# Graph network, four edge passes: batch rows read one batch ahead, and carries between tiles joined by masks in place of two scans

**Profile.** The page is one execution under the profiler, slowest core; times in us unless marked ns, Lnnn a source line. Parts: engine busy times, 40 slices in busy tenths (PEclk is TensorE's granted clock), DMA queues, the critical chain, the costliest instruction groups (busy, mean ns, idle before and its releaser), DMA issues. The chain is left out here.

```text
span 5194.5 us, 86274 instructions
## 1 busy us (share of the span) xinstructions
PE 3675.7 (71%) x13832; PEld 2593.6 (50%) x13833; DVE 3420.4 (66%) x9751; ACT 1930.0 (37%) x5438; POOL 3302.8 (64%) x3432
## 2 busy tenths in 40 slices
PE   7777777777798666666666588788878655555555
PEld 4455555555564555555555355555555444444444
DVE  6588888888843477777777467777777644444444
ACT  1366666666553511111111266666666300000000
POOL 0277777777300277777777576666666477777776
PEclk9877777777898777777777676766676677777777
DMA  3244444444210244444444233333333233333333
GB/s 95 65 128 126 126 126 126 126 126 126 82 32 0 82 121 115 111 112 114 112 111 114 68 107 104 102 101 102 100 102 102 69 108 111 112 111 112 111 112 100
DMA packets 345758, 533.31 MB, mean 103 GB/s; under 512 B 84200, under 2 KB 237899, under 8 KB 345675
## 3 DMA queue, kind: packets, MB, share of 16 engines
q0 software_dynamic: 146432, 386.15, 26.8%
q1 hardware_dynamic: 192187, 139.83, 9.4%
q10 hardware_dynamic: 7056, 6.48, 0.4%
HBM read 502.55 MB, written 29.61 MB: 102 GB/s over the span
## 5 line engine op out<-in xcount | busy, mean ns | idle before, releaser
L708 POOL DMA_INDIRECT e_rows<-table,e_stage x3328 | 3263.5, 981 | 1547.8 <-issue 1357.6
L753 PE MATMUL banks<-e_rows,e_hot 128*128 128x273 f32 (+2 forms) x4992 | 1693.4, 479 | 738.9 <-DMA e_rows<-table,e_stage 449.1
L760 DVE TENSOR_TENSOR acc<-acc,banks 128x273 f32 (+3 forms) x3328 | 1297.1, 390 | 772.1 <-PE banks L753 583.2
L753 PEld LDWEIGHTS banks<-e_rows,e_hot 128*128 128x128 f32 x4992 | 1112.3, 257 | 1010.7 <-issue 503.2
L753 PE MATMUL banks<-e_rows,e_weighted_hot 128*128 128x257 f32 x1664 | 684.4, 548 | 21.4 <-ACT e_weighted_hot L911 18.3
L875 ACT ACTIVATE e_apart<-const,dst_loc 128x128 bf16<-128x128 f32 x1664 | 507.2, 389 | 0.1
L719 ACT COPY e_stage<-src_idx 128x8 int32 (+1 forms) x416 | 79.5, 194 | 1009.1 <-DMA e_rows<-table,e_stage 986.9
L753 PEld LDWEIGHTS banks<-e_rows,e_weighted_hot 128*128 128x128 f32 x1664 | 387.7, 261 | 120.9 <-issue 31.5
L1566 DVE TENSOR_TENSOR e_rows<-e_rows,banks 128x384 f32<-128x384 f32 (+1 forms) x416 | 154.1, 411 | 170.8 <-DMA e_rows<-table,e_stage 145.0
L911 ACT ACTIVATE e_weighted_hot<-e_hot,e_weight 128x128 f32<-128x128 f32 x832 | 254.4, 388 | 16.4 <-ACT e_weight L906 14.7
L1198 DVE TENSOR_TENSOR e_rows<-e_rows,banks 128x1024 f32<-128x1024 f32 x208 | 252.4, 1214 | 0.0
(11 more groups left out here) (295 smaller groups left out, 5194.3 us busy)
## 6 DMA issues: line engine op xcount, KB each, us to landing
e_edge_in<-in_edge_attr SPq DMA_DIRECT2D x832, 80.0 KB
e_rows<-table,e_stage POOLq DMA_INDIRECT x3328, 2.7
e_node_rows<-node_line SPq DMA_DIRECT2D x104, 256.0 KB, 3.3
table<-n_row SPq DMA_DIRECT2D x49, 132.0 KB, 1.7
table<-fn_row ACTq DMA_DIRECT2D x49, 129.0 KB, 2.5
X<-in_x SPq DMA_DIRECT2D x1, 6272.0 KB, 22.8
values<-table SPq DMA_DIRECT2D x49, 128.0 KB, 2.0
table<-gn_row SPq DMA_DIRECT2D x49, 128.0 KB
```

The lines of the kernel that those rows point to most:

```text
L708: nc.gpsimd.indirect_dma_start(out=rows[:, u, q, 0:width], out_offset=None, in_=table, in_offset=bass.IndirectOffsetOnAxis(ap=stage[:, u, ...
L753: nc.tensor.matmul(banks[:, 2 + q % 4, 0:width], onehot, rows, start=True, stop=True).then_inc(summed_tile, 1)
L760: nc.vector.tensor_tensor(at, at, banks[:, 2 + q % 4, 0:width], ALU.add).then_inc(added, 1)
```

**Starting point.**

- median of three runs: 5203.55 us
- profiled execution: 5196.4 us
- its span (first to last instruction): 5194.5 us
- busy: PE, PEld, DVE, ACT, POOL: 3675.7, 2593.6, 3420.4, 1930.0, 3302.8 us
- mean granted TensorE clock: 0.76

**Reference program.**

```python
# layer 0: attention over 8 heads, then two batch norms and a feed-forward block
alpha = leaky_relu(s[src] + s[dst], 0.2)
m = segment_max(alpha, dst);  e = exp(alpha - m[dst])
msg = Vh[src] * (e / segment_sum(e, dst)[dst])[:, :, None]
attn = segment_sum(msg, dst)
# layer 1: rows filtered by edge features
msg = h[src] * (edge_attr_32 @ W_r2m.T + b_r2m) * C[:, None]
agg = segment_sum(msg, dst)
# layer 2: attention with one head, logits from the row and edge_attr_128
a = leaky_relu(sum((h[src] + e) * attn), 0.01)
m = segment_max(a, dst);  out = relu(segment_sum(h[src] * exp(a - m[dst]) / denom[dst], dst))
# layer 3: graph convolution
agg = segment_sum((x @ W)[src] * norm[:, None], dst);  out = relu(agg + b)
```

**Change tried.**

**Rows read ahead.** The block numbers of a batch and the two ranked blocks that it needs now stand side by side in one row of `lines`. The class `RowAhead` reads this row one batch early: in e0 and e2 between add(6) and add(7) of the batch before (in e0 behind the second `weigh`), in e1 and e3 behind `one_hot`. In e0 it reads 8 registers, in the other passes 12. For r = 0 the values go through registers kept across the branch. The loads at the top of the batch are gone, and those of `load_ranked` on VectorE inside the loops.

**Joins by mask.** `scan_on` and `scan_back` become `join_first` and `join_last`. The tile scans already give the right maximum within each tile; a carry matters only in a step's first or last segment. So `maxes = max(mask + carry, maxes)` with a mask that is 0 in the first (last) segment and -1e30 elsewhere, one SCALAR_TENSOR_TENSOR each. The masks lie behind the scan flags in `restart`: a row has 384 values instead of 129, and the lists' stage makes them by comparing each column's key with its left neighbour's, with column 0's and with column 127's.

```diff
-FLAGS = P + 1
+FLAGS = 3 * P
...
-        step_block = sb(top, "step_block", [1, STEPS], I32)
-        step_tile = sb(top, "step_tile", [1, STEPS], I32)
+        lines = sb(top, "lines", [P, BATCHES * ROW_REGS], I32)
+        batch_row = lines[0:1, :].rearrange("p (n c) -> p n c", c=ROW_REGS)
+        step_tile = lines[TILE_LINE:TILE_LINE + 1, 0:BATCHES * G]
...
+                    by_rank = banks[0:1, 4, 0:IN_LOOP].unsqueeze(2).broadcast_to([1, IN_LOOP, 2])
+                    for c, first in ((0, LAG), (1, LAG + 2)):
+                        turns_of = batch_row[:, first:BATCHES, G + c].rearrange("p (k u) -> p k u", u=2)
+                        v.tensor_scalar(turns_of, by_rank[:, 0:(BATCHES - first) // 2, :], 1.0, None, ALU.subtract)
...
-                    for bank in range(3):
-                        groups = min(3, GROUPS - 3 * bank)
-                        last = v.tensor_scalar(restart[:, 3 * bank:3 * bank + groups, :], banks[:, bank, 0:groups * FLAGS].rearrange("p (g e) -> p g e", g=groups),
-                                               0.0, -BIG, ALU.not_equal, ALU.mult)
+                    for g, bank in enumerate(change_banks):
+                        v.tensor_scalar(restart[:, g, :], banks[:, bank, 0:FLAGS], 0.0, -BIG, ALU.not_equal, ALU.mult)
...
+        class RowAhead:
+            def __init__(self, tag, count):
+                self.count = count
+                self.kept = [nc.vector.alloc_register(f"{tag}_ahead{q}") for q in range(count)]
+                self.loaded = None
+                self.read_kept(0)
+            def read_kept(self, n):
+                nc.vector.load(self.kept, batch_row[0:1, bass.ds(n, 1), 0:self.count].squeeze(1))
+            def of_turn(self, r):
+                if r == 0:
+                    return [nc.vector.snap(c, min_val=0, max_val=NB - 1) for c in self.kept]
+                return self.loaded
+            def read(self, n, r):
...
+                if r == RING - 1:
+                    self.read_kept(n)
+                else:
+                    self.loaded = nc.values_load_multi_w_load_instructions(
+                        batch_row[0:1, bass.ds(n, 1), 0:self.count].squeeze(1), engines=[DVE_ENGINE], min_val=0, max_val=NB - 1,
...
-                        def scan_on(n, w):
+                        def join_first(n, w):
                             dve.wait_ge(carry_ready, n + 1)
-                            v.tensor_tensor_scan(maxes[:, :], restart[:, w, 0:P], maxes[:, :], carry[:, 0:1], ALU.add, ALU.max).then_inc(scan_fwd, 1)
-                        def scan_back(n, w):
+                            v.scalar_tensor_tensor(maxes[:, :], restart[:, w, P:2 * P], carry[:, 0:1], maxes[:, :], ALU.add, ALU.max).then_inc(scan_fwd, 1)
+                        def join_last(n, w):
                             dve.wait_ge(scan_fwd, 2 * n + 2)
-                            v.tensor_tensor_scan(backwards, restart[:, w, 1:FLAGS][:, ::-1], backwards, carry[:, 1:2], ALU.add, ALU.max).then_inc(scan_ready, 1)
+                            v.scalar_tensor_tensor(maxes[:, :], restart[:, w, 2 * P:3 * P], carry[:, 1:2], maxes[:, :], ALU.add, ALU.max).then_inc(scan_ready, 1)
...
-                            blocks = load_blocks(DVE_ENGINE, j)
+                            blocks = ahead.of_turn(r)
-                            if k is not None:
-                                b = load_ranked(DVE_ENGINE, k)
-                            if last is not None and not even:
-                                b_last = load_ranked(DVE_ENGINE, last)
+                            if not many:
+                                b, b_last = blocks[G], blocks[G + 1]
...
                             add(6)
                             if many and more:
                                 weigh(j + 1, un, 1)
+                            ahead.read(j + 1, r)
                             if k is not None and not even:
                                 node.dve_refine(dve, k, 1)
                             add(7)
...
+                        ahead = RowAhead(tag, G if many else ROW_REGS)
...
                             if inside(j + 1):
                                 one_hot(j + 1, un)
+                            ahead.read(j + 1, u)
                             add(2)
```

More of the change, by code:

```diff
@@ L44 @@
 IN_LOOP = (BATCHES - LAG) // 2
+ROW_REGS = 12
+TILE_LINE = 32
 REFINES = 3
@@ L274, in build @@
                 at = {}
+                change_banks = (0, 1, 2, 3, 6, 7)
                 @blk.vector
@@ L727, in load_blocks, with end @@
             return nc.values_load_multi_w_load_instructions(
-                step_block[0:1, bass.ds(n * G, G)], engines=[engine], min_val=0, max_val=NB - 1,
+                batch_row[0:1, bass.ds(n, 1), 0:G].squeeze(1), engines=[engine], min_val=0, max_val=NB - 1,
                 skip_runtime_bounds_check_because="clamped when they were made")[1]
+        class RowAhead:
[11 more added lines that the diff above has]
+            def read(self, n, r):
+                if not inside(n):
+                    return
+                if r == RING - 1:
[3 more added lines that the diff above has]
+                        batch_row[0:1, bass.ds(n, 1), 0:self.count].squeeze(1), engines=[DVE_ENGINE], min_val=0, max_val=NB - 1,
+                        skip_runtime_bounds_check_because="clamped when they were made")[1]
+            def end(self):
+                for c in self.kept:
+                    nc.vector.free_register(c)
         def load_ranked(engine, k):
@@ L1311, in _ @@
                             node_turns(nc, DVE_ENGINE, batch)
+                        ahead.end()
+                        if not many:
                             for k in range(IN_LOOP - 1, NB):
@@ L1590, in batch @@
                             un, u2 = (u + 1) % RING, (u + 2) % RING
-                            blocks = load_blocks(DVE_ENGINE, j)
+                            blocks = ahead.of_turn(u)
                             first, second = k is not None and u % 2 == 0, k is not None and u % 2 == 1
-                            if k is not None and (second or not filtered):
-                                b = load_ranked(DVE_ENGINE, k)
+                            b = blocks[G]
                             def add(q):
@@ L1632, in batch @@
                             add(7)
+                        ahead = RowAhead(tag, ROW_REGS)
                         node_turns(nc, DVE_ENGINE, batch)
+                        ahead.end()
                         if filtered:
@@ L2336, in constants @@
     part("p_last")[P - 1] = 1
-    change = np.zeros((P, 3, FLAGS), np.float32)
-    change[p, 0, p] = 1
-    change[p[:-1], 0, p[1:]] = -1
-    change[P - 1, 0, P] = -1
-    change[P - 1, 1, 0] = -1
-    change[0, 2, P] = 1
-    part("change")[:] = change.reshape(P, 3 * FLAGS)
+    change = np.zeros((P, 3, P), np.float32)
+    for s, other in enumerate((np.maximum(p - 1, 0), 0 * p, 0 * p + P - 1)):
+        change[p, s, p] += 1
+        change[other, s, p] -= 1
+    part("change")[:] = change.reshape(P, FLAGS)
     part("minus_p")[:, 0] = -p
```

33 lines of the change are left out of this document (19 added, 14 removed).

**Effect.** The kernel now needs 2.4% less time.

| | before | changed |
|---|---|---|
| median, 4 runs each | 5202.97 us | 5076.25 us (5072.11 to 5081.27) |
| ratio | | 0.9757, 95% interval 0.974 to 0.9774 |
| span of the profiled execution | 5194.5 us | 5079.4 us |

A forecast was written before the change was run, and what follows sets the result against it. DVE was taken to bound e0, GpSimd's gathers e1 and e3, DVE with PE close e2. Terms -67 - 61 + 7 + 0 + 3 = -118 on 5196.4 gave 5078, with 7 to the median 5086 us; range 5038 to 5155.

The forecast's parts named there:

- e0: -67 expected: Pass e0: DVE's period falls under GpSimd's floor, so the batch goes from 10.74 to 10.10 us, -67 us.
- GpSimd's floor: All passes: GpSimd's gathers and the gaps between them allow no batch under 10.01 us.
- the 0.09 us above the floor: Pass e0: allowance for the ends and the branch, giving 10.10 us per batch over 10.01.
- -0.26 a batch for them beside -0.65 for the loads: DVE in e0: two joins save 0.26 us, loads gone from the top 0.65, period 9.83.
- e2: -61 expected: Pass e2: DVE's sum falls to 9.88 us, but PE keeps the batch at 10.30, -61 us.
- the exposed part: Pass e2: a twelve-register load of 0.76 us behind add(6), cover 0.42, leaves about 0.40 exposed.
- hold the pass at 10.30: Pass e2: PE doesn't keep up where the clock is low, so the batch takes 10.30 us.
- e1: +7 expected: Pass e1: lines 1573 and 1549 move against the gathers, +0.07 us per batch, +7 us.
- e3 and the lists: Pass e3 stays at the floor, 0; wider flags in the lists' stage cost +3 us.
- A clock that gives way to the faster batches: Rival in e0 and e2: PE's clock falls to about 0.61 in e2, PE bounds; 5147 us, chance 0.15.
- The loads were hidden: Rival in e0 and e2: the mid-batch load isn't hidden, its 0.6 or 0.76 us returns; about 5156, chance 0.08.
- The joins held: Rival, slower: joins with two SBUF inputs hold gathers in e0 and e2, e1 locks too; 5290 us, chance 0.04.

The follow-up runs named there:

- ahead_only: Changed kernel with the two joining scans back in place of the masked joins, rows still read ahead: 5129.61 us, ratio 0.9868.
- ahead_light: Kernel with rows read ahead and scans kept, one of the finished block's product's two accumulating multiplications left out in e2: 5104.11 us, ratio 0.9814.
- read10: Changed kernel with reads of 10 registers in place of 12 in e1, e2 and e3: 5111.05 us, ratio 0.9835.
- joins_twice: Changed kernel with each of the two joins done once more into an unused tile: 5129.39 us, ratio 0.9868.
- joins_only: Changed kernel with all register loads, ranked ones too, back at the top of the batch, masked joins kept: 5168.65 us, ratio 0.9946.
- before_split4: Kernel before the change with logit_products and one_hot in 4 pieces of 256 columns: 5122.93 us, ratio 0.9851.
- split4: Changed kernel with logit_products and one_hot of e1, and one_hot of e3, each in 4 instructions of 256 columns: 4989.31 us, ratio 0.9601.
- split4_two_reads: split4 with e2's row read in two loads, the ranked pair behind add(5), the eight behind add(6): 4989.14 us, ratio 0.9594.

**Why the prediction was right.**

*e0: -67 expected, -54.3 measured.* The mechanism held at each step. The load ahead is hidden behind `weigh` (no idle time between add(6) and add(7); 0.26 at the top, nearly all of it the branch), a join takes 345 ns as estimated, and the gain ended close over GpSimd's floor. The term that was mis-sized is the 0.09 us above the floor: it was 0.21. Part of it shows in the gathers of e0 as a group:

```profile
L719 POOL DMA_INDIRECT e_rows<-table,e_stage x832 | 797.1, 958 | 272.9 <-issue 252.1 <-ACT e_stage L730 11.3 <-PE banks L794 9.5
```

The mean is 958 ns for 947, 9 us in the pass; most of it is in gathers that began under a rescale (line 1248) or under the backward tile scan (1173). The other part is in idle stretches of GpSimd, eight of them 1.0 to 1.9 us long, one in every twelfth batch, always before the second gather. One such, POOL in order of time:

```profile
873.38 0.95 POOL L719 DMA_INDIRECT e_rows<-table,e_stage  x1 [0.30 <-issue]
876.11 0.95 POOL L719 DMA_INDIRECT e_rows<-table,e_stage  x1 [1.78 <-issue]
```

They were in the trace of before too, eight in e0 and seven in e2, where DVE's longer period may have hidden them; I hadn't looked for what stands in GpSimd's own stream. The changed kernel has seven in e2 as well, e1 and e3 have none. Without the joins two are left in e0 and none in e2, so they aren't a fixed price of so many gathers. What they are stays open.

*The joins in e0 and their share.* I had written -0.26 a batch for them beside -0.65 for the loads, cut at the floor. `ahead_only` shows that the loads alone reach the 10.22 of the changed kernel, 0.13 more than the 10.09 of my sum on DVE.

*e2: -61 expected, -74.1 measured.* The size was near by luck, the way to it wasn't right. DVE's idle before the rescale did fall as worked out (146.6 to 25.9 us, 1.16 a batch). The load of twelve took 0.85 at the median, not 0.76, and in the batches with refinement steps about 1.0; with it the exposed part was 0.56 a batch (0.35 to 0.91 between add(6) and add(7)), not 0.40. PE didn't hold the pass at 10.30: the period is 10.18. But above all the gain isn't a sum of DVE's terms: -21 and -8 make -74. DVE and PE wait for each other in turn, as the waits and `ahead_light` show, and what a delay in the ring costs hangs on its place (`read10`: 0.37 for 0.24; `joins_twice`: 0.34 for 0.69). The granted clock goes with it: 0.70 in before and 0.71 in `ahead_only`, 0.75 in the changed kernel and 0.77 without the joins, by windows of e2 without its first 160 us. Whether the higher clock shortens the batches or the evener batches get the higher clock isn't settled by these runs.

*e1: +7 expected, +11.2 measured.* Right by mechanism: the two long instructions moved against the gathers. The 7 was a slip in the sum: stretches of 0.62 and 0.47 in place of 0.97 for both are +0.12 a batch, 12.5 us, and 0.62 and 0.46 are what the gathers under the two lines show after. `joins_only` and `before_split4` bear it out from both sides.

*e3 and the lists.* +0.6 for 0 and +4.5 for +3.

*The rivals.* A clock that gives way to the faster batches didn't come; it rose. The loads were hidden in e0, and in e2 not wholly, as the forecast had it. The joins held hardly a gather: the longest of e0 and e2 are 1.18 and 1.13 us long as before, though a join has two SBUF inputs. In e0 65 gathers began under a join, and all of them together lost 0.3 us. A gather of 0.947 that ends 0.82 behind its cover loses something only if more than 0.13 us of the cover is left, and only two of the 65 took more than 0.99 us. With each join done twice 38 gathers of e0 that began under the third of the four took up to 1.04 us, so the joins aren't exempt.

The whole gained 3 us less than forecast by the profiled executions' difference (115 for 118) because e2's 13 us more made up for e0's 13 us less, which was luck: the two misses have different causes. The median of the changed kernel came 10 us under the forecast since here the profiled execution lay above the median (5081.27 to 5076.25) and in the kernel before below it.

The fastest kernels are `split4` with 4989.31 us, 4.0% under before (0.9601, interval 0.9585 to 0.9617), and `split4_two_reads`, which can't be told from it; in e1 `split4` leaves 22 us over the floor.

**What to carry to other kernels.**

Look for the floor of the engine that comes next before you add up gains: in e0 one of the two parts alone came within 0.21 us a batch of it, and the second was worth nothing. Where two engines wait for each other in a ring, as in e2, edits aren't terms of a sum; measure them together. When a GpSimd gather is stretched, see which VectorE instruction covers its start: a long one with two SBUF inputs is worth cutting in two or four, and here that brought 87 us, where the whole change had brought 127.

**What the runs showed of the hardware.**

- A register load on VectorE took 0.309 us for 1 register, 0.540 for 2, 0.598 for 8, 0.851 for 12 and 1.068 for 10 (medians): fewer registers can be dearer. Behind a 1.21 us instruction a load of 8 left no idle time; behind one of 0.42 a load of 12 added 0.56 us a batch.
- A pass at a lower granted clock can have TensorE busy for longer with less work: 804 us at 0.65 for 2444 matrix multiplications, 779 at 0.70 for 2528. What lowered the clock in that execution isn't shown.
- A gather is held by a covering VectorE instruction with two SBUF inputs until that one instruction ends (all but 4 of 308 in two traces with pieces), not until a row of them ends: it then ends 0.82 us behind it, and four pieces directly behind each other took 89 us off the gathers of a pass. None that began under a `tensor_reduce` of 1.22 us with one SBUF input took more than 0.96 us.
- GpSimd's stream of gathers has idle stretches of up to 1.9 us, one in every twelfth batch over most of e0 and e2, which vanish nearly or wholly when VectorE has 0.69 us less to do in a batch. Their cause is open.
